# Early output bias, a later reciprocal, and the last scaling on another engine, in a kernel of linear attention and a routed expert

## What was changed

The bias `BO` moves to another place in SBUF (behind `wproj`, where `WP1` stood), is loaded by SyncE ahead of the residual rows of block 6, and is scaled by VectorE in block 10 instead of by ScalarE ahead of the GELUs. `rstd1(i-3)` goes behind the divisions of block i. The norms of the last two blocks run on ScalarE behind the first four GELUs, with both roots ahead of both norms. In the last stage VectorE computes reciprocal and negative scaled mean, and ScalarE does the scaling; the root, reciprocal and scaling of a block's fourth tile come in the next block, behind its `W2` groups, and in the last block in their place. GpSimd has a new wait, for the last `qfT` transpose, ahead of the first `XB`.

```diff
--- before.py
+++ after.py
@@ -76,7 +76,7 @@
 
 SEMS = ("iota setup cst wo wo2_0 wo2_1 qf_last one wkc wqc qk_ps v_ps st_ps sq var std cr v kf pre pre8 stot "
         "sfree qf8 eo eoz xlb t_ps t s_ps s p_ps p qf mask var1 std1 rstd1 x1 wp rt1 rt2 rt3 rt4 rt5 idx bias "
-        "w2 g_ps g bo xb var2 std2 y st0 st1 m0 wk0 wk1 wk2 wk3 wq0 wq1 wq2 wq3 wv0 wv1 wv2 wv3 "
+        "w2 g_ps g bo xb var2 std2 rstd2 y st0 st1 m0 wk0 wk1 wk2 wk3 wq0 wq1 wq2 wq3 wv0 wv1 wv2 wv3 "
         "x0 x1b x2 x3 x4 x5 xr0 xr1 xr2 w1").split()
 
 
@@ -158,7 +158,7 @@
         olast = OSB[0:1, 1024:2048]
         iod = X1T[:, 0:256].bitcast(I32)
         att = [ATT[:, 2048 * i:2048 * (i + 1)] for i in range(2)]
-        BO = OSB[:, 0:2048].bitcast(F32)
+        BO = WP[:, 16384:18432].bitcast(F32)
         xr = [XR[:, 1024 * i:1024 * (i + 1)] for i in range(3)]
         kT = [KQ[:, 896 * i:896 * i + 256] for i in range(2)]
         qeo = [KQ[:, 896 * i + 256:896 * i + 768] for i in range(2)]
@@ -283,6 +283,8 @@
                     eng.dma_start(WO2[:, 0:4096], d["wo2"][:, 0:4096]).then_inc(s["wo2_0"], 16)
                     eng.dma_start(WO2[:, 4096:8192], d["wo2"][:, 4096:8192]).then_inc(s["wo2_1"], 16)
             eng.wait_ge(s["bo"], 1)
+
+            eng.wait_ge(s["t_ps"], T_AT["qfT", 2 * NO - 1] + 1)
             for i in range(NO):
                 eng.wait_ge(s["x1"], i + 1)
                 if i >= 2:
@@ -308,12 +310,13 @@
                 if i == 2:
 
                     eng.wait_ge(s["t_ps"], T_AT["rt", 0] + 1)
+                if i == 6:
+
+                    eng.wait_ge(s["t_ps"], T_AT["rt", 5] + 1)
+                    eng.dma_start(BO, d["bo"].broadcast_to([128, D])).then_inc(s["m0"], 16)
                 if i >= 3:
                     eng.wait_ge(s["x1"], i - 2)
                 eng.dma_start(xr[i % 3], d["xres"][128 * i:128 * (i + 1), :]).then_inc(s["xr%d" % (i % 3)], 16)
-
-            eng.wait_ge(s["t_ps"], T_AT["oT", NO - 1] + 1)
-            eng.dma_start(BO, d["bo"].broadcast_to([128, D])).then_inc(s["m0"], 16)
             for i in range(NO):
                 eng.wait_ge(s["y"], i + 1)
                 eng.dma_start(out_h[128 * i:128 * (i + 1), :],
@@ -771,18 +774,12 @@
                 if i >= 12:
                     x1T(tuse("x1T", i - 12).bitcast(BF16), i - 12).then_inc(s["t"], 1)
             norm1(NO - 3)
-            std1(NO - 2)
-            norm1(NO - 2)
-            std1(NO - 1)
-            norm1(NO - 1)
 
             def gwait(n):
 
                 eng.wait_ge(s["g_ps"], n + 1)
                 return gb[n % 4]
 
-            eng.wait_ge(s["m0"], 16)
-            eng.activation(BO, BO, AF.Copy, bias=0.0, scale=0.15).then_inc(s["bo"], 1)
             eng.wait_ge(s["bias"], 32)
             for sc in range(4):
                 for ft in range(16):
@@ -791,6 +788,11 @@
                         eng.wait_ge(s["p_ps"], p_wo(NO - 1) + 1)
                     eng.activation(HSB[:, 512 * ft:512 * (ft + 1)], g, AF.Gelu,
                                    bias=CF[:, C_B1 + ft:C_B1 + ft + 1]).then_inc(s["g"], 1)
+                    if sc == 0 and ft == 3:
+                        std1(NO - 2)
+                        std1(NO - 1)
+                        norm1(NO - 2)
+                        norm1(NO - 1)
                 if sc < 3:
                     for tc in range(4):
                         x1T(gwait(g_x1T(sc, tc)).bitcast(BF16), tc).then_inc(s["g"], 1)
@@ -798,12 +800,17 @@
                     g = gwait(g_r(sc, dt))
                     eng.activation(RT[:, 512 * dt:512 * (dt + 1)], g, AF.Identity,
                                    bias=CF[:, C_B2 + dt:C_B2 + dt + 1]).then_inc(s["g"], 1)
-                for tc in range(4):
-                    n = 4 * sc + tc
+
+                for n in range(4 * sc - 1 if sc > 0 else 0, 4 * sc + 3 if sc < 3 else NO):
                     o = 8 * (n % 2)
                     eng.wait_ge(s["var2"], n + 1)
                     eng.activation(st[:, o + 2:o + 3], st[:, o + 1:o + 2], AF.Sqrt, bias=CF[:, C_EPS4:C_EPS4 + 1],
                                    scale=1.0).then_inc(s["std2"], 1)
+                    if n >= 2:
+                        eng.wait_ge(s["st%d" % (n % 2)], 16 * (n // 2))
+                    eng.wait_ge(s["rstd2"], n + 1)
+                    eng.activation(YO[:, 1024 * (n % 2):1024 * (n % 2 + 1)], xr[n % 3], AF.Identity,
+                                   bias=st[:, o + 4:o + 5], scale=st[:, o + 3:o + 4]).then_inc(s["y"], 1)
 
         @blk.vector
         def _(eng):
@@ -1056,8 +1063,6 @@
                     eng.drain().then_inc(s["idx"], 1)
 
             for i in range(NO):
-                if i >= 3:
-                    rstd1(i - 3)
                 if i >= 2:
                     residual(i - 2)
                 for half in range(2):
@@ -1066,8 +1071,13 @@
                 if i == 0:
                     divide(pp[0], 1, olast[:, 0:512], 2)
                     divide(pp[1], 1, olast[:, 512:1024], 3)
+                if i >= 3:
+                    rstd1(i - 3)
                 if i + 2 < NO:
                     query_features(i + 2)
+                if i == 10:
+                    eng.wait_ge(s["m0"], 16)
+                    eng.tensor_scalar(BO, BO, 0.15, None, ALU.mult).then_inc(s["bo"], 1)
                 if i == 2:
                     router(3)
                 if i >= 2:
@@ -1081,7 +1091,16 @@
                 residual(i)
                 eng.drain()
                 var1(i)
-                rstd1(i)
+            rstd1(NO - 2)
+            rstd1(NO - 1)
+
+            def rstd2(n):
+                o = 8 * (n % 2)
+                eng.wait_ge(s["std2"], n + 1)
+                eng.reciprocal(st[:, o + 3:o + 4], st[:, o + 2:o + 3])
+                eng.drain()
+                eng.scalar_tensor_tensor(st[:, o + 4:o + 5], st[:, o:o + 1], -1.0, st[:, o + 3:o + 4],
+                                         ALU.mult, ALU.mult).then_inc(s["rstd2"], 1)
 
             for i in range(NO):
                 o = 8 * (i % 2)
@@ -1089,6 +1108,10 @@
                 n = p_out(i)
                 if i == 0:
                     eng.wait_ge(s["x1"], NO)
+                elif i % 4 == 0:
+                    rstd2(i - 1)
+                if i >= 3:
+                    eng.wait_ge(s["y"], i - 2)
                 eng.wait_ge(s["p_ps"], n + 1)
                 eng.wait_ge(s["xb"], i + 1)
                 eng.scalar_tensor_tensor(y, pp[n % 2][:], 0.15, XB[:, 1024 * (i % 2):1024 * (i % 2 + 1)],
@@ -1097,14 +1120,11 @@
                 eng.bn_stats(st[:, 16:22], y[:, 0:512])
                 eng.bn_stats(st[:, 22:28], y[:, 512:1024])
                 eng.drain()
+                if i >= 2:
+                    eng.wait_ge(s["y"], i - 1)
                 eng.bn_aggr(st[:, o:o + 2], st[:, 16:28]).then_inc(s["var2"], 1)
-                eng.wait_ge(s["std2"], i + 1)
-                eng.reciprocal(st[:, o + 3:o + 4], st[:, o + 2:o + 3])
-                eng.drain()
-                if i >= 2:
-                    eng.wait_ge(s["st%d" % (i % 2)], 16 * (i // 2))
-                eng.tensor_scalar(YO[:, 1024 * (i % 2):1024 * (i % 2 + 1)], y, st[:, o:o + 1], st[:, o + 3:o + 4],
-                                  ALU.subtract, ALU.mult).then_inc(s["y"], 1)
+                if i % 4 < 3 or i == NO - 1:
+                    rstd2(i)
 
     return nc
```

## The computation

```python
x = L0_attn_hidden_states                      # (4, 4096, 1024)
x = _layernorm(x + _L0_attn_ref(x, Wq, Wk, Wv, Wo, gamma, beta))
x = _layernorm(x + _L0_ffn_ref(x, Wp1, bp1, Wp2, bp2, W1, b1, W2, b2, Wo, bo))

# attention: 16 heads, 16 features per head squared to 256, 64 values per head
o = att @ v + qf @ state                       # causal, in chunks
z = einsum('bthk,bthk->bth', qf, cumsum(kf))
return (o / (z + EPS_Z)).reshape(B, T, 1024) @ Wo.T

# feed-forward: one expert of 8 per batch entry, chosen from its last row
sel = argmax(softmax(gelu(last @ Wp1 + bp1) @ Wp2 + bp2))
h = gelu(hidden @ W1[sel] + b1[sel])           # 1024 -> 2048
reasoned = h @ W2[sel] + b2[sel]               # 2048 -> 1024
out = reasoned @ Wo + bo
return hidden + 0.3 * out

def _layernorm(x, eps=1e-5):
    m = mean(x); v = var(x)
    return (x - m) / sqrt(v + eps)
```

## Where the time went without the edit

| | before |
|---|---|
| time, median of 3 runs | 736.0 us (734.21 to 772.55) |
| profiled execution | 738.84 us, span of its slowest core 737.0 us |
| spans of the cores | 718.7 to 737.0 us |
| TensorE matmul busy | 639.7 us (87%) |
| VectorE / ScalarE / GpSimd busy | 346.2 / 299.4 / 149.5 us |
| mean granted clock of TensorE, slowest core | 0.934 |

### Its profile

The page is one execution under the profiler, slowest core; times in us unless marked ns, Lnnn a source line. Parts: engine busy times, 40 slices in busy tenths (PEclk is TensorE's granted clock), DMA queues, the critical chain, the costliest instruction groups (busy, mean ns, idle before and its releaser), DMA issues.

```text
span 737.0 us, 12801 instructions; the slowest of 8 cores (718.7 to 737.0 us)
## 1 busy us (share of the span) xinstructions
PE 639.7 (87%) x4411; PEld 327.1 (44%) x4411; DVE 346.2 (47%) x771; ACT 299.4 (41%) x473; POOL 149.5 (20%) x203
## 2 busy tenths in 40 slices
PE   1799999999959967887798599997999799979992
PEld 0355555544546544544454245443544354434441
DVE  4388667888895854665556200072004400260016
ACT  0233336555545655656476344114421352123220
POOL 3010101221133315444444010031002200130011
PEclk9999999999956989979789889999999999999997
DMA  8933763221020014765566700011000200020002
GB/s 151 190 49 57 129 88 44 44 44 16 5 101 12 3 46 100 133 127 100 92 125 110 148 1 1 1 57 57 2 0 30 86 0 1 18 97 1 1 0 114
DMA packets 16254, 43.85 MB, mean 59 GB/s; under 512 B 2736, under 2 KB 2752, under 8 KB 15808
## 3 DMA queue, kind: packets, MB, share of 16 engines
q0 software_dynamic: 9136, 23.09, 21.0%
q1 hardware_dynamic: 7056, 19.96, 7.8%
HBM read 57.71 MB, written 8.39 MB: 90 GB/s over the span
## 4 chain that ended last, share of the span: by engine, by line
PE 68%; DVE 8%; DVEq 6%; ACT 6%; DMA 5%; issue 5%; POOL 1%; another core or an unknown queue 0%; ACTq 0%; SPq 0%; POOLq 0%
PE p L347 15%; PE p L606 15%; PE p L592 12%; PE p L337 6%; PE p L463 5%; DVEq L1096 4%; DMA osb<-bo 3%; DMA wproj<-wv 3%; PE p L362 2%; PE p L618 2%; PE p L445 2%; DVE xr L996 2%; DVE st L1097 2%; PE p L415 1%; ACT att L697 1%
## 5 line engine op out<-in xcount | busy, mean ns | idle before, releaser
L592 PE MATMUL p<-x1T,wproj 128*128 128x512 bf16 x512 | 118.6, 395 | 24.6 <-ACT wo_h L792 24.6
L1094 DVE SCALAR_TENSOR_TENSOR xr<-p,feat 128x1024 f32<-128x1024 f32 x16 | 19.4, 1215 | 229.0 <-PE p L618 229.0
L347 PE MATMUL p<-wproj 128*128 128x512 bf16 x512 | 119.6, 387 | 7.1 <-DMA wproj<-wv 7.1
L606 PE MATMUL p<-wo_h,pre 128*128 128x512 bf16 x512 | 111.1, 379 | 0.5 <-issue 0.2
L290 POOL TENSOR_TENSOR feat<-vx,osb 128x1024 f32<-128x1024 bf16 x16 | 34.1, 2135 | 290.2 <-DVE st L1100 267.7
L592 PEld LDWEIGHTS p<-x1T,wproj 128*128 128x128 bf16 x512 | 51.5, 101 | 91.1 <-issue 35.7
L347 PEld LDWEIGHTS p<-wproj 128*128 128x128 bf16 x512 | 50.3, 99 | 67.7 <-issue 12.4
L606 PEld LDWEIGHTS p<-wo_h,pre 128*128 128x128 bf16 x512 | 50.1, 98 | 60.4 <-issue 0.9
L636 ACT CAST vx<-p 128x512 bf16<-128x512 f32 x64 | 37.5, 587 | 82.1 <-PE p L347 82.1
L239 POOL TENSOR_SCALAR_AFFINE_SELECT att<-att 128x512 bf16<-128x512 bf16 x64 | 44.5, 717 | 107.9 <-ACT att L697 107.9
L792 ACT ACTIVATE wo_h<-p,cf 128x512 bf16<-128x512 f32 x64 | 42.7, 687 | 54.2 <-PE p L592 54.1
(11 more groups left out here) (173 smaller groups left out, 795.6 us busy)
## 6 DMA issues: line engine op xcount, KB each, us to landing
xr<-xres SPq DMA_DIRECT2D x16, 512.0 KB, 3.7
out<-qfT SPq DMA_DIRECT2D x16, 512.0 KB, 2.6
wproj<-xo POOLq DMA_DIRECT2D x16, 256.0 KB, 4.2
wproj<-xw POOLq DMA_DIRECT2D x16, 256.0 KB, 3.8
wproj<-wv POOLq DMA_DIRECT2D x4, 512.0 KB, 15.0
wo_h<-wo POOLq DMA_DIRECT2D x1, 2048.0 KB, 17.5
xn<-wo POOLq DMA_DIRECT2D x2, 1024.0 KB, 20.7
pre<-wk SPq DMA_DIRECT2D x4, 256.0 KB, 5.1
```

What stands on the lines that cost most here:

```text
L347: ins = eng.matmul(vb[n % 3], x[:, 128 * k:128 * (k + 1)], wv3[:, k, 512 * w:512 * (w + 1)], start=(k == 0), stop=(k == 7))
L592: ins = eng.matmul(g, W1E[:, 2048 * k + 128 * ft:2048 * k + 128 * (ft + 1)], x1t3[:, k, :], start=(k == 0), stop=(k == 7))
L606: ins = eng.matmul(g, W2E[:, 1024 * f + 128 * dt:1024 * f + 128 * (dt + 1)], HSB[:, 512 * f:512 * (f + 1)], start=(f == 0), stop=(f == 15))
```

## A guess before measuring

TensorE sets the pace from about 425 us, standing only where ScalarE holds its banks; before that it waits on VectorE. 9 + 14 + 3 + 10 = 36 us off 736.0, about 700, taken as 701; 8 in 10 between 691 and 714.

## Timing with the edit

Faster: a run takes 3.9% less time than it did.

The changed kernel took 705.64 us (median of 3 runs, 704.7 to 708.78) against 736.0 us; the ratio is 0.9609, with a 95% interval of 0.9535 to 0.9683. It is faster, by 30 us (29 us by the ratio).

What follows compares the result with a forecast made beforehand.

Steps and rivals of the forecast that it cites:

- Boundaries: Expert-stage block boundaries: GELUs freed some 5 us sooner, as much as each of three TensorE waits; 14 us off.
- Start of the expert stage: TensorE's 9.9 us wait for the first GELU, put down to the late bias load; loading it earlier takes 9 us off.
- Attention blocks: First norm's reciprocal behind the divisions mostly hides its 22.3 us wait for ScalarE's root; some returns; 10 us off.
- Tail: Last tiles: no 1.28 us table load for the second root, 0.81 us VectorE pass dropped in four tiles; 3 us off.
- The strongest way to no gain: Attention blocks: early 512 KB bias load and later norms starve residuals, about 3 us more per block; 738 us total.

## Looking back

### Why the prediction held, and where its terms were off

The forecast was 701 us in a range of 691 to 714, from four gains of 9, 14, 3 and 10 us. Measured were 705.6 us.

The main cause of the gain is the fourth tile's root taken in the next block. Alone, in the kernel before, it brought the time to 715.4 us (22 us less by its ratio, 0.9703), and without it the changed kernel took 726.4 us, about 20 us more. Before, ScalarE stayed with that root, and its GELUs, which free TensorE's four banks, came late: three waits of about 5 us, and behind each the clock stood at about half of its rate (0.53 in the first 1.8 us), which cost 1.7 us more. With the root deferred alone a block took 71.6 us instead of 78.3, three times 6.7 us: that is 20 of the 22 us.

**Boundaries, 14 us forecast: right in size, by luck in part.** The forecast said all three waits would vanish. They fell from 4.9 to 1.9 us (3.0 us a boundary, 9 us in all), because ScalarE now scales the third tile (1.24 us) ahead of the table load and its bias operation on VectorE is held for 1.57 us by GpSimd's addition. With VectorE scaling again the waits were gone and the expert stage took 284.8 instead of 289.3 us. What made up for it was left out of the forecast: on the slowest core the clock no longer fell behind the boundaries, 1.7 us each (22.6 to 20.9 us for about the same matmuls). A block's period went from 78.3 to 73.3 us, 15 us in three. Two errors of about 5 us cancelled, and the second rests on a chance: on four of the eight cores the clock still fell behind one or two waits of 1.96 us.

**Start of the expert stage, 9 us forecast: right for the wait, with a term missing.** The wait of 9.9 us became 0.6 us, and about 1.7 us of halved clock behind it went too. The forecast put all of the wait down to the bias. The bias came last, but the norms of the last blocks stood ahead of the GELUs too and would have held them for more than half as long. Before, on core 6:

```profile
412.60 1.22 DVE L996 TENSOR_TENSOR xr<-xr,p 128x1024 f32<-128x1024 f32 x1 [4.68 <-DMA xr<-xres]
...
416.80 1.24 ACT L719 ACTIVATE vx<-xr,st 128x1024 bf16<-128x1024 f32 x1 [0.87 <-DVE st L1014]
421.42 1.06 ACT L785 ACTIVATE osb<-osb 128x1024 f32<-128x1024 f32 x1 [3.38 <-DMA osb<-bo]
```

The last norm, itself behind the last residual rows, ended at 418.04; from there the bias held ScalarE for 4.4 us more (3.38 us of waiting and 1.06 us of scaling). So of the 9.9 us some 4.4 us is the bias alone, an estimate from these rows, and the rest needed the norms' later place as well. With the bias loaded late again, and the norms left late, the time rose to 716.4 us, by about 10.5 us: the late bias by itself is enough for a long wait; the norms alone in their old place were not tried. What the forecast did not see is that the early bias also lets GpSimd's first two additions start inside the last attention block. There they held a one-column operation of VectorE for 3.81 us, and the stretch to the first expert matmul grew from 9.3 to 16.0 us on the slowest core. With those additions kept back the stretch was 8.6 to 9.4 us again, but the time stayed at 705.4 us. In part the last residual rows took the gain: they still landed at 406 us, and on two cores of the longer die TensorE waited 2.8 and 3.2 us for the norms behind them instead of 0.6. On the slowest core it was 1.25 us, and why the rest did not show there is open.

**Attention blocks, 10 us forecast: right, though less sure.** TensorE's wait for the residual went from 20.0 us to one wait of 4.5 us, and part came back, as the forecast said, as 8.0 us of short waits for ScalarE's copies of the transposed queries and one of 4.4 us for its copy of keys and queries. Longer die against longer die the blocks took 12.8 us less on the slowest core. With the reciprocal back ahead of the residual they took 174.5 to 180.7 us, as in the kernel before, and the time was 714.3 us. Net of the stretch above, which needs both the late reciprocal and the early additions, this part is worth 7 to 9 us, give or take 6. On a second chip, in one profiled execution, the late reciprocal shortened the longer die's blocks by only 4 us (173.6 to 169.9 us in the median) and the longest of them not at all.

**Tail, 3 us forecast: the mis-sized term.** From where the chain of waits enters the last output tiles to the end it took 27.0 us before (709.99 to 737.0) and 26.2 us after (677.74 to 703.9): 0.8 us. The forecast took the table load of 1.28 us and the dropped passes of 0.81 us off the chain. The timeline after shows what really sets a tile's pace, on core 1:

```profile
684.12 0.21 DVE L1125 BATCH_NORM_AGGREGATE st<-st 128x2 f32<-128x12 f32 x1
...
684.47 2.13 POOL L292 TENSOR_TENSOR feat<-vx,wproj 128x1024 f32<-128x1024 bf16 x1 [53.57 <-DVE st L1125]
...
685.06 1.57 DVE L1102 SCALAR_TENSOR_TENSOR st<-st 128x1 f32<-128x1 f32 x1
686.55 1.21 DVE L1117 SCALAR_TENSOR_TENSOR xr<-p,feat 128x1024 f32<-128x1024 f32 x1
```

And before, on core 6:

```profile
716.29 0.21 DVE L1100 BATCH_NORM_AGGREGATE st<-st 128x2 f32<-128x12 f32 x1
716.58 1.28 ACT L805 ACT_TABLE_LOAD   x1 [5.81 <-DVE st L1100]
716.65 2.14 POOL L290 TENSOR_TENSOR feat<-vx,osb 128x1024 f32<-128x1024 bf16 x1 [57.11 <-DVE st L1100]
...
718.58 0.81 DVE L1106 TENSOR_SCALAR qfT<-xr,st 128x1024 f32<-128x1024 f32 x1
719.31 1.22 DVE L1094 SCALAR_TENSOR_TENSOR xr<-p,feat 128x1024 f32<-128x1024 f32 x1
```

GpSimd's addition, released by the variance, runs 2.13 us. Before, the table load hid under it: from the end of the aggregate to the next tile's addition it took 2.81 us with the table load, and 2.75 us in the next tile, which had none. After, the small operation waits until GpSimd's addition ends, and it takes 2.22 us. That is 0.6 us less, and at the very end ScalarE's 1.24 us stands where VectorE's 0.81 us stood.

**The strongest way to no gain**, by the forecast, was that the early bias load starves the residual rows of the attention blocks. It did not come about: the attention blocks became shorter on both dies.

The parts left out singly, 20.7, 10.8 and 8.6 us, add up to 40 us against 30 measured. The sum is no budget: leaving out the deferral also brings back the 2 us by which ScalarE's scaling worsens a boundary, and leaving out either of the others also takes the 6 us of GpSimd's additions away. The late place of the two norms was not tried by itself, and the rows above say that it has a share in the start of the stage.

### What to carry to other kernels

When an engine frees the banks of another, look at what stands last in its queue before it turns to them, and move that one small operation behind the next batch: one deferred root was worth 22 us. The wait that ends last is not the only one: ask where the engine would stand without it, as with the bias, behind which norms stood. Price a standing TensorE with the slower clock behind it, here 1.7 us on top of each 5 us, and at times on top of 2 us. When something is loaded earlier, ask what its arrival sets free: here two additions of GpSimd, which held VectorE at the worst place; and put no pass on an engine ahead of work that frees banks, even if the engine is otherwise idle: here that left 1.9 us at each boundary.

### What the runs showed of the hardware

A VectorE operation on one column can cost as much as GpSimd's whole work: 0.16 us, where GpSimd was idle, became 1.57 us beside one addition of GpSimd (2.13 us) and 3.81 us beside two in a row (4.31 us), each time ending with it. The operation reads two columns from SBUF. Statistics, with one input, were not held. The kernel with the reciprocal ahead of the residual shows both in its timeline (core 1):

```profile
404.63 4.31 POOL L292 TENSOR_TENSOR feat<-vx,wproj 128x1024 f32<-128x1024 bf16 x2
...
405.67 0.69 DVE L1009 BATCH_NORM_STATS2 st<-xr 128x6 f32<-128x512 f32 x1
...
407.80 0.17 DVE L1019 RECIPROCAL st<-st 128x1 f32<-128x1 f32 x1 [0.49 <-ACT st L715]
408.04 0.93 DVE L1021 SCALAR_TENSOR_TENSOR st<-st 128x1 f32<-128x1 f32 x1
```

The Trainium skill, "SBUF — State Buffer", Who interferes with whom, says that a VectorE instruction with two SBUF inputs contends with a GpSimd instruction that reads SBUF, and that one with at most one SBUF input doesn't, outside the 2-port performance modes; where they contend, the one issued second is blocked until the other ends. These rows agree; that VectorE does not get its turn between two additions in a row is what the 3.81 us add to it. The kernel before has an operation with one tensor as its input that was held as well: its last scaling took 2.02 us beside GpSimd's addition and 0.81 us without, and ended 0.55 us after it. Whether it runs in a 2-port mode no run here shows.

The granted clock fell behind each wait of 4.8 to 5.1 us of the kernel before, on every core (0.53 in the first 1.8 us behind one of 5.1 us). Behind waits of 1.95 to 1.97 us in the changed kernel it fell six times of 16 and stayed at 1.00 ten times, and it stayed at 1.00 behind all eight of 1.8 us. A fall cost 1.7 us: the first 50 steps from matmul to matmul took 12.5 instead of 10.8 us.

In each profiled run the attention blocks of one die took longer (medians apart by 7 to 18 us). The die goes with the chip and not with the kernel: in the spans, cores 0 to 3 are longer in all 23 executions recorded on one chip, those of the kernel before too, by 2 to 20 us, and cores 4 to 7 in all 16 on another, by 5 to 18 us. On the cores of that die ScalarE waited for something that the trace doesn't name in the kernel, as on core 1 after the change, 215 to 375 us:

```profile
ACT kq L684 <- remote: 23.8, 6, 7.4
```

On the other die no such line stands, in this run or in the kernel before. What it waits for was not tried, and it stays open. It spreads the slowest core by more than the few us that VectorE's scaling gains, which therefore shows in the stage and not clearly in the time.
